# One embedding product for the last token tiles of two images, and a new order of the steady loop

**Trace summary.** The page is one execution under the profiler, slowest core; times in us unless marked ns, Lnnn a source line. Parts: engine busy times, 40 slices in busy tenths (PEclk is TensorE's granted clock), DMA queues, the critical chain, the costliest instruction groups (busy, mean ns, idle before and its releaser), DMA issues. The chain is left out here.

```text
span 2722.5 us, 63813 instructions
## 1 busy us (share of the span) xinstructions
PE 2567.4 (94%) x19106; PEld 1558.3 (57%) x19106; DVE 2357.9 (87%) x6801; ACT 1915.2 (70%) x4325; POOL 2181.5 (80%) x2596
## 2 busy tenths in 40 slices
PE   5889999999999999999999999999999999999875
PEld 3445656665655666665566656566656556665443
DVE  5788999999899999899999989989998999998742
ACT  1677777777777777777777777777777777777742
POOL 1688888888888888888888888888888888888741
PEclk8999999999999999999999999999999999999986
DMA  4687877788787788887878878877887787886741
GB/s 133 119 144 135 145 140 143 136 154 145 137 141 144 139 147 150 139 147 135 145 140 150 150 136 145 140 142 138 153 146 136 140 144 141 147 149 122 118 83 35
DMA packets 1345817, 372.58 MB, mean 137 GB/s; under 512 B 1255201, under 2 KB 1344065, under 8 KB 1345473
## 3 DMA queue, kind: packets, MB, share of 16 engines
q1 hardware_dynamic: 1345472, 368.49, 75.5%
HBM read 56.07 MB, written 14.45 MB: 26 GB/s over the span
## 5 line engine op out<-in xcount | busy, mean ns | idle before, releaser
L2268 POOL TENSOR_TENSOR probs<-en,probs 128x441 f16<-128x441 f32 x896 | 915.3, 1045 | 125.7 <-ACT probs L1208 121.5
L1197 ACT ACTIVATE sm<-sm,nmx 128x441 f32<-128x441 f32 x896 | 584.1, 655 | 226.8 <-DVE nmx L1678 226.6
L2262 POOL TENSOR_SCALAR en<-sm,rec 128x441 f32<-128x441 f32 x896 | 586.4, 668 | 162.2 <-DVE rec L1685 162.1
L1678 DVE CUSTOM_DVE_ANT_0 sm<-scores,mask 128x441 f32<-128x441 f32 x896 | 515.0, 612 | 78.2 <-PE scores L678 29.9
L1208 ACT ACTIVATE probs<-sm,rec 128x441 f16<-128x441 f32 x896 | 544.9, 656 | 53.2 <-DVE rec L1685 27.7
L721 PE MATMUL front<-wtok_s,patches 128*128 128x256 f32 x1536 | 370.3, 392 | 16.5 <-DMA patches<-xt 16.5
L721 PEld LDWEIGHTS front<-wtok_s,patches 128*128 128x128 f32 x1536 | 285.7, 192 | 90.8 <-issue 46.4
L1768 DVE MATCH_REPLACE8 score<-top,score 128x441 f32<-128x441 f32 x512 | 304.7, 603 | 0.0
L1766 DVE MAX8 top<-score 128x8 f32<-128x441 f32 x512 | 288.5, 605 | 1.2
L711 PE MATMUL rest<-probsT,v_h 128*64 128x441 f16 x2048 | 240.4, 355 | 13.1 <-DVE fx_l L1596 10.9
L646 PE MATMUL front<-zT,wqkv_h 128*128 128x441 f16 x512 | 181.3, 354 | 8.0 <-DVE q_l L1596 4.8
(11 more groups left out here) (238 smaller groups left out, 7155.1 us busy)
## 6 DMA issues: line engine op xcount, KB each, us to landing
patches<-xt SPq DMA_DIRECT2D x96, 384.0 KB, 4.2
probsT<-probs SPq DMA_TRANSPOSE x1024, 3.3
patches<-xt SPq DMA_DIRECT2D x64, 192.0 KB, 3.3
out<-res SPq DMA_DIRECT2D x32, 384.0 KB
swT<-sw_hl SPq DMA_TRANSPOSE x128, 3.2
out<-res SPq DMA_DIRECT2D x32, 57.0 KB
probsT<-wqkv SPq DMA_DIRECT2D x1, 1024.0 KB, 5.8
probsT<-wout SPq DMA_DIRECT2D x2, 512.0 KB, 8.5
```

Of the source, the lines that this page charges most:

```text
L1197: A_(sm[n][:, 0:TOKENS], sm[n][:, 0:TOKENS], ACT.Exp, scale=-1.0, bias=nmx[:, n:n + 1], accum_out=den[:, n:n + 1]).then_inc(exp_done, 1)
L1678: V.tensor_tensor_reduce(out=sm[n][:, 0:TOKENS], in0=score_banks[n][:, 0:TOKENS], in1=mask[B.turn()][:, t, 0:TOKENS], scale=-SCALE, scalar ...
L2262: G_.tensor_scalar(en[j][:, 0:TOKENS], sm[n][:, 0:TOKENS], rec[:, n:n + 1], 1.0, ALU.mult, ALU.mult)\
L2268: G_.tensor_tensor(probs[n][:, 1, 0:TOKENS], en[j][:, 0:TOKENS], probs[n][:, 0, 0:TOKENS], ALU.subtract)\
```

**Starting point.**

| what | value |
|---|---|
| time, median of 3 runs | 2721.16 us (2720.45 to 2725.14) |
| the profiled execution: its time, its span | 2724.26 us, 2722.5 us |
| busy TensorE (PE) | 2567.4 us, 94% |
| busy VectorE (DVE) | 2357.9 us, 87% |
| busy GpSimd (POOL) | 2181.5 us, 80% |
| busy ScalarE (ACT) | 1915.2 us, 70% |
| mean granted clock of TensorE | 0.979 |

**Computes.**

```python
h = einsum('bnk,ek->bne', patches, W) + b          # embedding, k = 768, e = 256
h = h + attention(layernorm(h))                    # 8 heads of 64; each token sees its 32 nearest neighbours
h = h + slice_attention(layernorm(h))              # softmax over 64 slices, attention among the slices, back to tokens
```

**Patch.** For an even image the last `tok` now takes 64 tail columns of its own image and 64 of the odd image behind it, in one product. VectorE adds the bias for the even image into both halves of the partitions, and copies the odd image's rows, also twice, into a new tile `next_tail`. At the last tile of an odd image TensorE computes nothing: it passes its slot of the ring with an empty instruction, VectorE adds the bias to `next_tail`, and no patches are loaded. The ring's slots stay as they are. At the same time the order of the steps in `body`, `opening` and `closing` of SyncE, TensorE, ScalarE, VectorE and GpSimd is another; of this the diff shows parts of TensorE's and VectorE's loops.

```diff
@@ SyncE: load @@
-                prior = (G, t - 2) if t >= 2 else (G.back(1), t + 2)
+                if t == NT - 1 and G.turn():
+                    return
+                prior = (G, t - 2) if t >= 2 else (G.back(1), t if t % 2 and not G.turn() else t + 2)
...
-                        sp.dma_start(patches[t % 2][:, :, j * HALF:(j + 1) * HALF], src[:, :, TAIL0:NP])\
+                        sp.dma_start(patches[t % 2][:, :, j * HALF:(j + 1) * HALF],
+                                     xt[G.index() + j][:, :, TAIL0:NP])\
                             .then_inc(patches_in[t % 2], 16)
@@ TensorE: tok @@
-                pe.wait_ge(patches_in[t % 2], G.count(*((32, (16, 32)[t // 2]) if t % 2 == 0 else (48, (16, 48)[t // 2]))))
                 bank_ = empty(front, "tok", t, turn)
+                if t == NT - 1 and G.turn():
+                    pe.wait_ge(*front.holds("tok", G, t - 1))
+                    pe.nop(nofuse=True).then_inc(front.full_of("tok"), 1)
+                    return
+                if t % 2 == 0:
+                    pe.wait_ge(patches_in[0], G.count(32, 16 + 8 * t))
+                elif G.turn():
+                    pe.wait_ge(patches_in[1], 64 * (G.index() // 2) + 64)
+                else:
+                    pe.wait_ge(patches_in[1], 64 * (G.index() // 2) + (16 if t == 1 else 48))
@@ VectorE: tok @@
-                V.tensor_tensor(hX[:, t, :], front.bank_of("tok", t, G)[:, 0:E], btok_s[:], ALU.add)\
-                 .then_inc(front.free_of("tok"), 1)
+                bank_ = front.bank_of("tok", t, G)
+                own, other = FOLDS
+                if t < NT - 1:
+                    V.tensor_tensor(hX[:, t, :], bank_[:, 0:E], btok_s[:], ALU.add).then_inc(front.free_of("tok"), 1)
+                elif G.turn():
+                    V.tensor_tensor(hX[:, t, :], next_tail[:], btok_s[:], ALU.add).then_inc(front.free_of("tok"), 1)
+                else:
+                    V.tensor_tensor(hX[own, t, :], bank_[own, 0:E], btok_s[own, :], ALU.add)
+                    V.tensor_tensor(hX[other, t, :], bank_[own, 0:E], btok_s[own, :], ALU.add)
+                    V.tensor_copy(next_tail[own, :], bank_[other, 0:E])
+                    V.tensor_copy(next_tail[other, :], bank_[other, 0:E]).then_inc(front.free_of("tok"), 1)
@@ TensorE: body, two of the places @@
+                if B is not None:
+                    score_step(B, 2)
+                    score_step(B, 3)
                 if F is not None:
                     gram(turn, F, 0)
...
                 if F is not None:
                     score_step(F, 0)
+                if A is not None:
+                    tokens(turn, A, 0)
+                if F is not None:
+                    qk(turn, F, "q", 2)
                     score_step(F, 1)
-                    qk(turn, F, "q", 2)
-                    score_step(F, 2)
-                if A is not None:
-                    tokens(turn, A, 0)
+                if A is not None:
                     tokens(turn, A, 1)
@@ VectorE: body, one of the places @@
+                if B is not None:
+                    masks(B, 1)
+                    recips(B, 1)
                 if F is not None:
                     gram(turn, F, 0)
                     gram(turn, F, 1)
```

More of the change, by code:

```diff
@@ L499, in body @@
                 Z, A, B, F, G = turn.roles()
+                if G is not None:
+                    load(G, 0)
                 if Z is not None:
@@ L545, in body @@
                     turn_probs(B, 10)
+                if Z is not None:
+                    store(Z)
             def opening():
@@ L912, in body @@
                 Z, A, B, F, G = turn.roles()
+                if B is not None:
+                    score_step(B, 2)
+                    score_step(B, 3)
                 if F is not None:
                     gram(turn, F, 0)
-                    gram(turn, F, 1)
                 if Z is not None:
                     token_tr(turn, Z)
-                if B is not None:
-                    qk(turn, B, "k", 2)
+                if F is not None:
+                    gram(turn, F, 1)
                 if Z is not None:
@@ L922, in body @@
                 if B is not None:
-                    score_step(B, 3)
-                    score_step(B, 4)
+                    qk(turn, B, "k", 2)
                 if Z is not None:
@@ L945, in body @@
                     score_step(B, 6)
+                    vals(turn, B, 3)
                 if Z is not None:
@@ L948, in body @@
                     outputs(turn, Z, 1)
[L949 to L953, removed]
                 if B is not None:
                     qk(turn, B, "k", 3)
+                if Z is not None:
+                    outputs(turn, Z, 2)
+                    outputs(turn, Z, 3)
                 if A is not None:
@@ L960, in body @@
                     proj(turn, A, 3)
+                if F is not None:
+                    qk(turn, F, "q", 0)
                 if B is not None:
@@ L970, in body @@
                 if B is not None:
-                    score_step(B, 9)
+                    pv(turn, B, 0)
                 if F is not None:
                     gram(turn, F, 2)
+                if B is not None:
+                    score_step(B, 9)
+                    score_step(B, 10)
+                if F is not None:
                     gram(turn, F, 3)
[L975 to L978, removed]
                 if G is not None:
                     tok(turn, G, 1)
+                if B is not None:
+                    score_step(B, 11)
+                    score_step(B, 12)
                 if F is not None:
                     qk(turn, F, "k", 0)
+                if B is not None:
+                    pv(turn, B, 1)
                 if A is not None:
@@ L994, in body @@
                     tok(turn, G, 3)
+                if A is not None:
+                    fxs(turn, A, 0)
                 if F is not None:
@@ L997, in body @@
                 if A is not None:
-                    fxs(turn, A, 0)
                     fxs(turn, A, 1)
+                    fxs(turn, A, 2)
                 if F is not None:
                     qk(turn, F, "q", 1)
-                if A is not None:
-                    fxs(turn, A, 2)
                 if B is not None:
@@ L1345, in body @@
                     exps(B, 1)
+                if Z is not None:
+                    token_cols(turn, Z)
+                if B is not None:
                     high_probs(B, 0)
                 if Z is not None:
-                    token_cols(turn, Z)
                     token_q(turn, Z)
@@ L1352, in body @@
                     high_k(B, 2)
-                    exps(B, 2)
                 if Z is not None:
                     token_exp(Z)
+                if B is not None:
+                    exps(B, 2)
                 if A is not None:
                     high_out(A, 3)
-                if B is not None:
-                    high_probs(B, 2)
-                    high_v(turn, B, 0)
                 if Z is not None:
                     attn_cols(turn, Z)
+                if B is not None:
+                    high_v(turn, B, 0)
+                    high_probs(B, 2)
+                if Z is not None:
+                    blends(turn, Z)
                 if B is not None:
@@ L1366, in body @@
                 if Z is not None:
-                    blends(turn, Z)
+                    mixes(turn, Z, 0)
                 if B is not None:
@@ L1371, in body @@
                 if Z is not None:
-                    mixes(turn, Z, 0)
                     mixes(turn, Z, 1)
@@ L1411, in body @@
                 if B is not None:
+                    exps(B, 12)
                     high_probs(B, 11)
                 if A is not None:
+                    fxs(turn, A, 0)
                     logit_exp(A, 2)
                     logit_exp(A, 3)
-                if F is not None:
-                    high_k(F, 1)
-                if B is not None:
-                    exps(B, 12)
-                if A is not None:
-                    fxs(turn, A, 0)
                     fxs(turn, A, 1)
@@ L1425, in body @@
                 if A is not None:
+                    fxs(turn, A, 2)
+                if F is not None:
+                    high_q(F, 1)
+                if G is not None:
+                    high_z(G, 1)
+                if F is not None:
+                    high_k(F, 1)
+                if A is not None:
                     high_sw(A, 2)
-                    fxs(turn, A, 2)
             def opening():
@@ L1899, in body @@
                     neighbours(F, 0, 0)
-                if B is not None:
-                    row_minima(B, 3)
                 if Z is not None:
@@ L1908, in body @@
                     token_attn(Z)
-                if A is not None:
-                    low_out(A, 3)
                 if F is not None:
@@ L1913, in body @@
                 if B is not None:
+                    recips(B, 2)
```

(149 more changed lines are left out.)

321 lines of the change are left out of this document (143 added, 178 removed).

**Forecast.** The prediction took TensorE to bound the kernel where the change acts: 2721 us, less 46 us of dropped products, plus 6 us of new waits, gave about 2681 us, with a range of 2669 to 2699 us.

**After the run.** New time over old: 1.0355, so slower.

The changed kernel takes 2819.56 us (median of 4 runs, 2819.32 to 2820.27) against 2721.41 us before. The ratio is 1.0355, with a 95% interval of 1.0343 to 1.0367: 98 us slower, where 40 us less were forecast. The profiled execution has a span of 2817.6 us against 2722.5 us, at a mean granted clock of 0.971 against 0.979.

A forecast was written before the change was run, and what follows sets the result against it.

The forecast's parts named there:

- TensorE bounds the kernel where the change acts, so the dropped work of 43 to 46 us comes off the end: Embedding products on TensorE, busy 78.57 of an 80 us turn: dropping sixteen removes 43 to 46 us from the path.
- VectorE has 1.2 us more in an even turn but keeps its slack: VectorE's half adds and copies: 1.2 us more per even turn, 0.6 us on average, 94% busy, with less slack.
- The new order may add 0.2 us of wait a turn, 6 us in all: TensorE's waits in the steady turns: the new order may cut or make some; 0.2 us more a turn allowed, 6 us.
- The other side that the prediction named: Short turns: chain waits through VectorE, 2 us each cancelling the gain, 2.5 us ending near 2750 us; slower given 0.05.
- The closing is worth a few us either way: The closing, 122 us: its chains are untouched by the dropped products; reordering may be worth a few us either way.

**Why the prediction was wrong.**

The main cause of the measured outcome, 98 us slower, is the new order of the steps. Without the shared product it costs 94 us (2813.5 us against 2719.8 us for the kernel before, run beside it); the shared product in the old order costs 11 us (2731.0 us). Most of the order's loss is in the steady turns, 69 us of the 88 by which the span of its profile grew. The clearest single part of it is the place of the second of the four embedding products of a turn. The new order puts it straight behind gram 3, where VectorE has not yet emptied the PSUM bank of gram 2 that it writes, and TensorE stalls for 1.8 us in every turn. Moving this one step to that place in the kernel before, with nothing else changed, made it 84 us slower (2805.3 us against 2721.4 us). That number does not carry over to the changed kernel: in the kernel before the move also made VectorE wait 2.2 us a turn for a score product that then stood behind it. In the new order this score product stands ahead, and filling the stall gave back 21 to 22 us.

In the new order itself the loss is no single wait. With that stall filled by other products the new order without the shared product fell from 2813.5 only to 2792.3 us (the changed kernel from 2819.6 to 2797.5 us), and TensorE waited 1.1 us further on, for a bank that VectorE empties late. With that one and a late step of ScalarE moved too it fell to 2778.6 us. These three places hold about half of the steady loss. Which of the other moves make up the rest was not isolated; the opening and closing of the new order account for 17 us of the 53 us by which this last kernel's span is longer than before (4 and 13 us, before the first steady turn and behind the last).

Point by point:

- *TensorE bounds the kernel where the change acts, so the dropped work of 43 to 46 us comes off the end.* The size of the work was right: the group of embedding products lost 46.4 us. The step failed. With the shared product in the old order, and even with VectorE's two copies and second half add left out, the kernel took 2721.6 us against 2721.4 us: nothing was gained. A busy share of 98% says that TensorE has little room, not that it alone sets the length. The timeline of the kernel before has the sign. In it, two of TensorE's three waits of a turn come within 10 us of the end of the product that was to be dropped (the third, of 0.54 us for GpSimd, comes at 1347.16 us):

```profile
1327.89 2.86 PE L721 MATMUL front<-wtok_s,patches 128*128 128x256 f32 x12
...
1336.50 0.39 PE L646 MATMUL rest<-wfx_h,z2T 128*128 128x512 f16 x1 [0.50 <-DVE fx_l L1596]
...
1340.14 0.94 PE L711 MATMUL rest<-probsT,v_h 128*64 128x441 f16 x8 [0.39 <-DVE fx_l L1596]
```

  VectorE's timeline in the same turn, from the wait that starts its stretch to the next one:

```profile
1308.48 0.42 DVE L1729 TENSOR_TENSOR hX<-front,btok_s 128x256 f32<-128x256 f32 x1 [1.06 <-PE front L721]
...
1330.26 0.69 DVE L1816 TENSOR_TENSOR sw<-rest,lmax 128x512 f32<-128x512 f32 x1
1331.37 0.42 DVE L1816 TENSOR_TENSOR sw<-rest,lmax 128x256 f32<-128x256 f32 x1 [0.42 <-POOL sw_hl L2324]
```

  From 1308.48 to 1330.95 us VectorE does not wait once. So from the first embedding product to the fx products two branches run side by side, TensorE's and VectorE's, and TensorE's ended 0.5 us ahead of VectorE's. What was taken out of TensorE's branch became waits at its end: with the shared product in the old order and without VectorE's extra work, TensorE's idle time in an odd turn rose by 2.6 us, against a product of 2.86 us, and the turn stayed at 80.1 us.

- *VectorE has 1.2 us more in an even turn but keeps its slack.* The size was right (1.3 us measured), the slack was not: VectorE's 7 us of idle time a turn lie outside the stretch of 22.5 us above, in which it has none. With the two copies and the second half add the kernel with the shared product in the old order took 2731.0 us, without them 2721.6 us: 9 us over 15 pairs of turns, 0.6 us a pair. The extra work lengthens the even turn from 80.1 to 81.2 us, and the odd one gives part of it back with 79.6 us. So VectorE, too, sets the length of the turn.

- *The new order may add 0.2 us of wait a turn, 6 us in all.* This is the step that decided the outcome. The term was set without a row: the orders of TensorE and VectorE were in the diff, and no place was checked against the time at which the other engine releases its bank. Measured, a steady turn of the new order alone is 82.6 us against 80.1 us, 2.5 us more. The other side that the prediction named, 2 to 2.5 us of new waits for VectorE a turn, had the size and the engine right, but not the place. It put them into the short turns that the sharing makes, while the new order without the sharing, in which no turn is short, has them in every turn. It was given a chance of 5%, and a time of 2750 us since it still counted the dropped work as a gain. (By its own terms the gain is gone from 1.5 us a turn on; 2 us in thirty turns are 60 us against 46.)

- *The closing is worth a few us either way.* The sum put it at nothing. It grew by 11.4 us, and the opening, which the sum does not name, by 7.4 us; which of the moves there did it was not isolated.

The Trainium skill, page "Perfetto Trace Analysis", section "Optimization Strategy", advises to find the gaps between slices on the engine that one optimizes and to see which semaphore ends them. The trace bears that advice out here: TensorE had three gaps in a turn before the change, and the two shown above already named VectorE's fx_l. The same page, section "Identifying the Most-Contended Engine", says that the engine with the highest occupancy is the one to optimize first (for TensorE it judges the headroom by other measures than the busy share of its matmuls). Taken by the busy share, the measurement differs here: 46 us less on the busiest engine, at 98% in the steady turns, gave 0 us, since a second engine held the same stretch.

**What to carry to other kernels.**

When an engine is busy for 98% of a stretch, look at what its last 2% wait for, and where. If they lie right behind the work that is to be dropped and name a second engine that ran without a gap up to there, expect the dropped work to come back as longer waits. In a kernel with in-order lists and rings of two banks, judge a new order place by place: for each product, when does the other engine empty the bank that it writes, and what work stands between. One embedding product, moved ahead of 3.7 us of other products in the kernel before, cost 84 us, 3% of the time.

**What the runs showed of the hardware.**

The granted clock of TensorE can fall behind a wait of about 2 to 3 us in a stream that is otherwise full. In the changed kernel, around the wait of 2.86 us that ends at 1375.71 us, the windows read (length, busy us and count of TensorE, its weight loads, VectorE, ScalarE and GpSimd; PEclk is the third value from the end):

```profile
1372.50:1375.50 3.00, 0.35 (x8) 0.08 (x2) 2.97 (x10) 2.35 (x5) 3.00 (x4) 1.00 0.73 179
1375.50:1382.00 6.50, 6.29 (x23) 2.64 (x24) 4.62 (x18) 2.99 (x8) 6.11 (x10) 0.74 0.99 188
```

The granted clock falls to a mean of 0.74 behind the idle stretch, that is, TensorE runs at 1.2 instead of 2.4 GHz for about half of these 6.5 us. At most 1.7 us are lost by it (0.26 x 6.5 us). It comes in some turns and not in others. From 200 to 2500 us the changed kernel has nine such stretches: eight behind a wait of 2.86 us, which came 13 times, and one behind a wait of 1.77 us. The new order without the shared product has three, each behind its wait of 1.87 us; 10 us around that wait in one of these turns, and in the turn behind it, without the fall, read:

```profile
1185.00:1195.00 10.00, 8.14 (x42) 4.99 (x37) 9.41 (x25) 5.76 (x14) 10.00 (x10) 0.83 0.88 165
1265.00:1275.00 10.00, 8.13 (x62) 4.58 (x58) 9.39 (x24) 7.54 (x18) 9.63 (x11) 1.00 0.58 111
```

The three turns took 84.0 to 84.1 us, where the usual one takes 82.3. The kernel before has no such stretch between 200 and 2500 us. Summed over slices of 5 us, the missing clock is 17 us in the changed kernel and 5 us in the new order without the shared product. These are upper bounds, worked out from the granted clock, for its share of the 76 and the 69 us by which their steady turns grew: the clock adds to the loss and is not its main cause. The Trainium skill, page "TensorE: Matmul & The Clock Gate", section "Part 1: The HAM clock gate", says that the clock gate passes half of the pulses by default and that activity releases it. The trace agrees, with the 0.74 behind a stretch in which TensorE was busy for 0.35 of 3.00 us.
